# A decoder block on eight cores: state-space drives as float32 products on 64 array rows, a reordered lead-in, and the second row's attention work moved

### Which function is being tuned?

```python
# state-space layer (b = 16, L = 64, 1024 channels d, 16 states n)
x, gate = split(hidden @ W_in.T)
x = silu(causal_conv4(x) + conv_b)
ts, Bm, Cm = (rms(part) for part in split(x @ W_x.T, [32, 16, 16]))
dt = softplus(ts @ W_dt.T + b_dt)
A = -exp(A_log)
def step(state, t):                        # state: b x d x n
    dA = exp(dt[t][..., None] * A)
    state = state * dA + (dt[t] * x[t])[..., None] * Bm[t][:, None, :]
    y = einsum('bdn,bn->bd', state, Cm[t])
out = ((y + x * D) * silu(gate)) @ W_out.T
# attention, 8 heads of 64
qh = softmax(Wq @ q, over channels of a head) * 64 ** -0.5
kh = softmax(Wk @ ctx, over positions);  vh = Wv @ ctx
context = einsum('bhdn,bhen->bhde', kh, vh)
out = normalise(Wo @ einsum('bhde,bhdn->bhen', context, qh) + bo) * g * 8
# feed-forward, 1792 wide
out = (silu(x @ gate_w.T) * (x @ up_w.T)) @ down_w.T
```

### Which lines change?

The drive of a unit becomes one float32 product on 64 of the 128 array rows, those of its batch row: the dt-times-x tile is transposed once for both batch rows and kept unsplit, and the B diagonals are one float32 tile of 128 x 1024 instead of four times as much in two parts. The two drives of a pair are issued one after the other, into four banks instead of three. The attention keeps one bank instead of two. In the lead-in only 8 of the 16 gate products stay ahead of the loop (the count per half is unchanged; the others are in steps 4 to 7), fewer of them stand ahead of the first scores and of dt, and the order on VectorE and ScalarE is another, with the first scan ahead of two of the score maxima. The decays run a pair further ahead. The second batch row's context products and matrices go to steps 34 and later, the last matrix behind the first queries; the product by C of the last unit goes to VectorE. In the query stage the sums and reciprocals run one tile behind instead of two.

```diff
-DRIVES, ERING = 3, 4
-SUM_LAG, GATED_LAG, BACK_LAG, COPY_LAG, OUT_LAG = 2, 3, 6, 7, 8
+DRING, SRING, PRING, QRING, YRING = 4, 4, 3, 4, 4
+DRIVES, ERING = 4, 4
+SUM_LAG, GATED_LAG, BACK_LAG, COPY_LAG, OUT_LAG = 2, 3, 6, 7, 9
...
-PIECES = 2 * 2 * KC
+PIECES = 2 * KC
...
-READY_STEP, KEY_STEP = {1: 7}, {0: 1, 1: 14}
+READY_STEP, KEY_STEP = {1: 11}, {0: 1, 1: 17}
...
+LATE = {"ctx": 6, "mat": 7}
+
+DU_STEP, TURN_STEP, COPY_STEP = -7, -6, -5
 
...
-            if (j > 0 or name not in ("ready", "key"))
-            and (READY_STEP if name == "ready" else KEY_STEP)[j] + after == step]
+            if (j > 0 or name not in ("ready", "key")) and (j, engine, name) != (1, "dve", "mat")
+            and (j, engine, name, c) != (1, "pe", "mat", 1)
+            and (READY_STEP if name == "ready" else KEY_STEP)[j] + after + j * LATE.get(name, 0) == step]
...
-        drive_ps, y_ps, out_ps, att_ps, prep_ps = [bank[0], bank[1], bank[3]], bank[2], bank[4], bank[5:7], bank[7]
+        drive_ps = [bank[0], bank[1], bank[3], bank[5]]
+        y_ps, out_ps, att_ps, prep_ps = bank[2], bank[4], bank[6], bank[7]
...
+        gate_ps = [att_ps, out_ps]
+        lead_ps = [bank[2], bank[3], bank[5], bank[2]]
 
...
-        diag_hi, diag_lo = lb("diag_hi", [P, BC, NS, L], F32R), lb("diag_lo", [P, BC, NS, L], F32R)
+        diag, b_tok = lb("diag", [P, NS, L]), lb("b_tok", [P, NS])
...
-            def diagonals(b, g):
-                pool.wait_ge(b_lo_done, 1)
+            def diagonals(g):
+                pool.wait_ge(b_done, 1)
                 states = slice(g * GS, (g + 1) * GS)
-                for part, diag in ((b_hi, diag_hi), (b_lo, diag_lo)):
-                    ins = pool.tensor_tensor(
-                        diag[:, b, states, :], two_eyes[:, :].unsqueeze(1).to_broadcast([P, GS, L]),
-                        part[:, b, states].unsqueeze(2).to_broadcast([P, GS, L]), ALU.mult)
-                ins.then_inc(diag_first, 1)
+                pool.tensor_tensor(diag[:, states, :], two_eyes[:, :].unsqueeze(1).to_broadcast([P, GS, L]),
+                                   b_tok[:, states].unsqueeze(2).to_broadcast([P, GS, L]),
+                                   ALU.mult).then_inc(diag_done, 1)
 
...
-            gate_exps(0)
             softplus(0)
             act.wait_ge(neg_done, 1)
             decays(0, 0)
-            du_high(0)
             decays(0, 1)
-            du_high(1)
             decays(1, 0)
+            copy_du(1)
             decays(1, 1)
+            gate_exps(0)
             softplus(1)
+            decays(2, 0)
+            decays(2, 1)
             for s in range(UNITS + COPY_LAG):
-                if s // 2 + 2 < UNITS // BC:
-                    decays(s // 2 + 2, s % 2)
+                if s // 2 + 3 < UNITS // BC:
+                    decays(s // 2 + 3, s % 2)
                 if s == 0:
-                    gate_exps(1)
-                if s == 1:
                     gate_sigmoids(0)
                 if s == 2:
                     softplus(2)
-                if s == 3:
-                    gate_sigmoids(1)
-                if s == 5:
+                if s == 6:
                     act.wait_ge(const_done, 2)
                     copy_ucat()
-                for d in chunk_at(s, HIGH_STEP):
-                    du_high(d)
+                if s == 8:
+                    gate_exps(1)
+                if s == 10:
+                    gate_sigmoids(1)
+                for d in chunk_at(s, COPY_STEP):
+                    copy_du(d)
...
+            def last_product():
+                u = UNITS - 1
+                d, g, b = unit(u)
+                dve.wait_ge(scan_done, UNITS)
+                dve.tensor_tensor(prod[:, u // BC % PRING, :, b, :], state[:, u % SRING, :, :],
+                                  c_all[:, g * GS:(g + 1) * GS, b, :], ALU.mult).then_inc(last_prod_done, 1)
+
             softplus(0)
             dt_times_x(0)
-            gate_bound(0)
+            dt_times_x(1)
+            copy_du(0)
             first_row_maximum(1)
-            du_low(0)
-            dt_times_x(1)
+            scan(0)
             first_row_maximum(2)
+            scan(1)
             first_row_maximum(3)
             dve.wait_ge(km_done, KC)
             dve.tensor_scalar(nkm[:, :], km[:, :], -1.0, None, ALU.mult).then_inc(nkm_done, 1)
-            scan(0)
-            diagonals(0, 1)
-            du_low(1)
-            scan(1)
             softplus(1)
             for s in range(UNITS + GATED_LAG):
                 if 2 <= s < UNITS:
                     scan(s)
+                if s == UNITS:
+                    last_product()
                 if s == 2:
-                    gate_bound(1)
+                    gate_bound(0)
                 if s == 3:
                     softplus(2)
                 if s == 4:
                     gate_silu(0)
-                if s == 5:
+                    dve.wait_ge(const_done, 2)
+                if s == 9:
+                    gate_bound(1)
+                if s == 11:
                     gate_silu(1)
...
+            for c in range(2):
+                keys("mat", 1, c)
...
                 if t < TILES:
                     query_maxima(t)
-                if 2 <= t < TILES + 2:
-                    query_sums(t - 2)
+                if 1 <= t < TILES + 1:
+                    query_sums(t - 1)
                 if t < TILES:
                     subtract_maxima(t)
-                if 2 <= t < TILES + 2:
-                    invert_sums(t - 2)
...
+                pe.transpose(prep_ps[:, 2 * P:3 * P], du[:, d % 2, :], ident[:, :]).then_inc(du_t_full, 1)
+
+            def drive(q):
+
+                d, g = q // NG, q % NG
+                if q == 1:
+                    pe.wait_ge(km_done, 3)
+                    pe.wait_ge(diag_done, NG)
+                if q == 0:
+                    pe.wait_ge(diag_done, 1)
+                if BC * (q + 1) > DRIVES:
+                    pe.wait_ge(scan_done, BC * (q + 1) - DRIVES)
+                if g == 0:
+                    pe.wait_ge(du_t_done, d + 1)
                 for b in range(BC):
-                    mm = pe.transpose(prep_ps[:, (2 + b) * P:(3 + b) * P],
-                                      du[:, d % 2, b, :, :].rearrange("p s l -> p (s l)"), ident[:, :])
-                mm.then_inc(du_t_full, 1)
-
-            def drive(u):
-
-                d, g, b = unit(u)
-                if u < DRIVES:
-                    pe.wait_ge(km_done, KC)
-                else:
-                    pe.wait_ge(scan_done, u - DRIVES + 1)
-                if u % CHUNK == 0:
-                    pe.wait_ge(du_t_done, d + 1)
-                if u < CHUNK:
-                    if (g, b) == (1, 0):
-                        pe.wait_ge(diag_rest, 1)
-                    else:
-                        pe.wait_ge(diag_first, g + b + 1)
-                to = drive_ps[u % DRIVES][:, :]
-                states = slice(g * GS, (g + 1) * GS)
-                pe.matmul(to, du_t[:, d % 4, b, :], diag_hi[:, b, states, :].rearrange("p n l -> p (n l)"),
-                          start=True, stop=False)
-                pe.matmul(to, du_t[:, d % 4, b, :], diag_lo[:, b, states, :].rearrange("p n l -> p (n l)"),
-                          start=False, stop=True).then_inc(drive_full, 1)
+                    half = slice(64 * b, 64 * b + 64)
+                    pe.matmul(drive_ps[(BC * q + b) % DRIVES][:, :], du_t[half, d % 4, :],
+                              diag[half, g * GS:(g + 1) * GS, :].rearrange("p n l -> p (n l)"),
+                              start=True, stop=True).then_inc(drive_full, 1)
 
...
+            ssm(PAIRS - 2)
             gate_pieces(0, 2)
-            ssm(PAIRS - 2)
-            gate_pieces(2, 5)
             ssm(PAIRS - 1)
-            gate_pieces(5, 8)
+            gate_pieces(2, 4)
             pe.wait_ge(const_done, 1)
             pe.wait_ge(sq_done, 1)
             pe.matmul(ssm_ps[0:64, P:2 * P], means[0:64, :], sq[0:64, :], start=True, stop=True).then_inc(mean_full, 1)
-            gate_pieces(8, 10)
-            pe.wait_ge(conv_step, PAIR_TAPS * PAIRS)
-            pe.wait_ge(cs_lo, 1)
-            for c in range(KC):
+
+            def first_row_scores(c):
+                if c == 0:
+                    pe.wait_ge(conv_step, PAIR_TAPS * PAIRS)
+                    pe.wait_ge(cs_lo, 1)
+                if c == 3:
+                    pe.wait_ge(km_done, 1)
                 pe.matmul(lead_ps[c][:, :], wk_hi[:, c * P:(c + 1) * P], cs[0][:, :], start=True,
                           stop=True).then_inc(lead_full, 1)
+
+            for c in range(3):
+                first_row_scores(c)
             need(pe, "wdt")
             pe.wait_ge(tst_done, 1)
             project_dt(0)
             pe.wait_ge(bcn_done, 1)
-            for b in range(BC):
-                mm = pe.matmul(ssm_ps[:, 2 * P + b * NS:2 * P + (b + 1) * NS],
```

(92 more changed lines are left out.)

73 lines of the change are left out of this document (26 added, 47 removed).

### What did one profiled run look like?

How to read it: one execution, slowest core, us unless ns; L and a number is a source line. 1 busy time by engine, 2 the same in 40 slices (tenths; PEclk the granted TensorE clock), 3 DMA queues, 4 the chain that set the end, 5 groups by cost and what they waited for, 6 DMA issues and landing times.

```text
span 180.2 us, 2798 instructions; the slowest of 8 cores (176.2 to 180.2 us)
## 1 busy us (share of the span) xinstructions
PE 138.9 (77%) x704; PEld 99.9 (55%) x704; DVE 104.3 (58%) x194; ACT 89.7 (50%) x248; POOL 71.6 (40%) x91
## 2 busy tenths in 40 slices
PE   0399798299559799695897997794597788999850
PEld 0398576157448556573773575361255544888730
DVE  0037727898575676879708279036997363355442
ACT  2025736189994976566558150011458645133701
POOL 6002206838675688181965528420356200000000
PEclk9999999955988999999699999999659999999998
DMA  5899803894199100000000000199999500000001
GB/s 132 224 320 357 289 17 107 238 377 127 51 347 347 74 0 0 4 4 0 0 0 0 0 4 0 51 318 336 286 332 340 238 0 0 4 0 2 0 0 58
DMA packets 5067, 22.44 MB, mean 124 GB/s; under 512 B 1563, under 2 KB 1819, under 8 KB 3900
## 3 DMA queue, kind: packets, MB, share of 16 engines
q1 hardware_dynamic: 4044, 11.15, 19.6%
q0 software_dynamic: 864, 11.01, 18.6%
q10 hardware_dynamic: 144, 0.10, 0.2%
HBM read 21.99 MB, written 0.27 MB: 124 GB/s over the span
## 4 chain that ended last, share of the span: by engine, by line
PE 48%; DVE 14%; issue 11%; ACT 10%; DMA 7%; POOL 5%; SPq 3%; DVEq 1%; ACTq 0%; POOLq 0%
PE bank L1216 7%; DMA wing<-in_w_gate_half 7%; PE bank L1001 5%; ACT decay L485 5%; DVE state L724 5%; PE bank L1065 4%; PE bank L1017 3%; PE bank L983 3%; POOL prod L365 3%; PE bank L940 3%; PE bank L1237 3%; SPq L249 3%; PE bank L1198 2%; PE bank L985 2%; PE bank L1164 2%
## 5 line engine op out<-in xcount | busy, mean ns | idle before, releaser
L365 POOL TENSOR_TENSOR prod<-state,c_all 128x512 f32<-128x512 f32 x32 | 41.4, 1310 | 24.3 <-DVE state L724 24.3
L485 ACT ACTIVATE decay<-dt,neg_a 128x126 f32<-128x126 f32 x128 | 39.5, 388 | 0.7 <-DVE dt L680 0.6
L724 DVE TENSOR_TENSOR_SCAN state<-decay,bank 128x512 f32<-128x512 f32 x32 | 38.0, 1211 | 1.4 <-PE bank L985 0.9
L983 PE MATMUL bank<-diag_hi,du_t 128*128 128x512 f32 x32 | 18.7, 584 | 13.0 <-DVE state L724 9.6
L1001 PE MATMUL bank<-ident,prod 128*128 128x128 f32 x128 | 18.4, 291 | 0.5 <-POOL prod L365 0.5
L983 PEld LDWEIGHTS bank<-diag_hi,du_t 128*128 128x128 f32 x32 | 6.9, 217 | 20.2 <-issue 19.8
L1001 PEld LDWEIGHTS bank<-ident,prod 128*128 128x128 f32 x128 | 16.2, 152 | 3.3 <-issue 2.5
L922 PE MATMUL bank<-xt,win 128*128 128x128 f32 x64 | 9.6, 320 | 7.4 <-DMA win<-in_w_x_half 7.4
L985 PE MATMUL bank<-diag_lo,du_t 128*128 128x512 f32 x32 | 14.5, 452 | 0.0
L639 DVE SCALAR_TENSOR_TENSOR xs<-bank,consts,xs 128x126 f32<-128x126 f32 (+2 forms) x24 | 6.5, 338 | 13.6 <-ACT xs L425 13.6
L403 POOL TENSOR_TENSOR eq<-xq,qr 128x512 f32<-128x512 f32 x8 | 8.3, 1042 | 13.0 <-DVE qr L833 13.0
(11 more groups left out here) (167 smaller groups left out, 276.7 us busy)
## 6 DMA issues: line engine op xcount, KB each, us to landing
gw<-in_gate_w POOLq DMA_DIRECT2D x2, 1792.0 KB, 12.4
uw<-in_up_w POOLq DMA_DIRECT2D x2, 1792.0 KB, 13.7
dw<-in_down_w POOLq DMA_DIRECT2D x2, 1792.0 KB, 22.1
win<-in_w_x_half SPq DMA_DIRECT2D x4, 512.0 KB, 8.6
wing<-in_w_gate_half SPq DMA_DIRECT2D x2, 1024.0 KB, 14.0
wout<-in_w_out SPq DMA_DIRECT2D x1, 2048.0 KB, 9.2
c_all<-c_mem SPq DMA_DIRECT2D x2, 512.0 KB, 4.3
gs_bc<-in_gate_s SPq DMA_DIRECT2D x1, 896.0 KB, 14.6
```

What stands on the lines that cost most here:

```text
L365: pool.tensor_tensor(prod[:, u // BC % PRING, :, b, :], state[:, u % SRING, :, :], c_all[:, g * GS:(g + 1) * GS, b, :], ALU.mult).then_inc ...
L485: ins = act.activation(decay[:, q % DRING, :, n, 1:L], dt[:, d, :].rearrange("p (b l) -> p b l", b=BC)[:, :, 1:L], ACT.Exp, scale=neg_a[:, ...
L724: dve.tensor_tensor_scan(state[:, u % SRING, :, :].rearrange("p n l -> p (n l)"), decay[:, q % DRING, b, :, :].rearrange("p n l -> p (n l) ...
L983: pe.matmul(to, du_t[:, d % 4, b, :], diag_hi[:, b, states, :].rearrange("p n l -> p (n l)"), start=True, stop=False)
```

### How long did it take before?

| quantity | before |
|---|---|
| time, median of 3 runs (lowest to highest) | 181.09 us (180.34 to 182.42) |
| the profiled execution's own time, and span of its slowest core (core 3) | 181.78 us, 180.2 us |
| spans of the 8 cores | 176.2 to 180.2 us |
| mean granted TensorE clock of core 3 | 0.929 of full speed |
| busy of the span: TensorE, VectorE, ScalarE, GpSimd | 138.9 us (77%), 104.3 us (58%), 89.7 us (50%), 71.6 us (40%) |
| chain that ended last, by engine | TensorE 48%, VectorE 14%, issue 11%, ScalarE 10%, DMA 7%, GpSimd 5% |

### What was predicted before the run?

TensorE, then VectorE, was taken to bound the time before the first scan, and no engine to be full inside the scans. 181 - 6.5 (lead-in) - 1 (scans) + 2.5 (end) = 176 us, range 171 to 181.

### Did it help?

New time over old: 1.089, so slower.

The kernel became slower: 197.12 us median (196.56 to 197.8) against 180.81 us for the kernel before on the same chip, a ratio of 1.089 with a 95% interval of 1.080 to 1.097. Forecast were 176 us and a gain.

A forecast was written before the change was run, and what follows sets the result against it.

The forecast's parts named there:

- Lead-in: Ahead of the first scan: 2.5 us before dt and 4 us behind it, so scans start about 6.5 us earlier.
- Drives: In the scans: a float32 pair takes 1.08 us against 0.92 us; sixteen pairs cost 2.5 us more.
- The rival by which the halves do not overlap: Drives 0.9 us each, 16 pairs 14 us more, TensorE binds the scans, about 188 us; slower by over 1% 0.08.
- The scans: Scan loop: TensorE about 2 us heavier, VectorE over 3 us lighter; 0 to 2 us gained, counted as 1.
- The end: Behind the last sums: context products ahead of the last output product and the last matrix lose about 2.5 us.
- The shorter lag of the query sums: Query stage: returns half of the 2 us for which the last matrix holds VectorE.
- the last matrix: In front of the query maxima: holds VectorE 2 us, of which the shorter lag returns half.

### Why was the prediction wrong?

The prediction said 176 us, a gain of 5 us; measured were 197.1 us against 180.8. The main cause is the place of the paired float32 drives in TensorE's program. Before the change a single drive stood first in each step and waited for that step's scan. A pair needs two free banks; first in the even step it waits for the scan of the odd step that follows, in front of gate products, key scores and the sum over states. VectorE, in order too, waits for those before it scans on: a circle. With the pair alone moved to the end of its step, and every product kept, the kernel took 185.1 us, 12.0 us less; with the sum over states put ahead of it as well, 184.0 us, and the scans took 76.2 us, against 75.8 us before the change and 91.5 us in the changed kernel. Whether single drives in the same four banks would do without the circle was not run.

- Lead-in: forecast 6.5 us earlier, from fewer gate products ahead of dt and a shorter list on VectorE. Right in its size and mostly in its parts: the first scan starts at 30.7 us instead of 36.4, 5.7 us earlier; 1.4 us of that came ahead of the first dt-times-x product, where 2.5 were counted, and 4.3 us behind it, where 4 were. But the sum kept this lead to the end, and it did not last: the eleventh scan starts at 62.6 us, against 62.7 before, and at 60.1 to 62.0 us in the three reordered kernels (pair last, sum first, both).
- Drives: forecast 1.08 us a pair against 0.92, since the two row halves overlap. Right: 1.06 us in the chain. The rival by which the halves do not overlap, with 0.9 us a drive, did not come about; the time was slower for another reason.
- The scans: forecast a gain of 0 to 2 us, as a balance of busy time, TensorE 2 us heavier and VectorE over 3 us lighter. This is the step that failed: they became 15.6 us longer. The balance itself came out: at the same mean clock, 0.89, TensorE was busy 65.2 us in the scans of the kernel with pair and sum moved, 1.4 us more than before the change, and VectorE is busy 3.7 us less in the changed kernel. It left out where each product stands in the order: TensorE's waits for scans in front of the drives rose from 9.6 to 17.3 us, VectorE's for the sums it gates from 10.9 to 22.7 us, and for key scores from 0.4 to 6.3 us.
- That loss has two parts. From the first scan to the eleventh the eight cores take 31.5 to 32.5 us instead of 24.8 to 26.4, and here the lead of the lead-in goes: on the slowest cores it was 4.1 us at the fourth scan (39.2 us instead of 43.4) and gone by the eighth (56.5 instead of 55.9), where VectorE waited 6.7 us for a sum behind four gate products and the value product. The order explains a part of this only: with pair and sum moved this stretch still takes 28.6 to 29.3 us. With the sum alone moved, the slowest core reached the eighth scan at 49.5 us and then waited 7.8 us for the second half of the gate, whose products the change had postponed into the scans; no run took these products out, so their share is not shown. The second part, from the eleventh scan to the end of the last, takes 55.6 to 59.7 us instead of 47.9 to 49.5, and it is the pair's place in full: with the pair last it takes 47.7 to 47.8 us on every core.
- The attention's one remaining bank: in the scans TensorE waited 2.2 us in all in front of the attention's products until VectorE or ScalarE had finished with the one before, so this is a small part at most.
- Load and clock as the cause: with the drives' operands rounded to one pass, the pair cost 0.5 us, less than before the change, and the kernel still took 195.3 us. The load of the drives is not the main reason. The lower clock has a part on the slowest core, where it is 0.50 from 93 to 104 us, behind a stretch in which TensorE was busy 2.6 of 4.3 us. But core 0, which has the full clock there, needs 88.2 us for its scans against 73.0 before, 15.2 us more, and 76.0 us with the pair last: the loss and its cure are as large without this drop. Behind the eleventh scan core 0 has the full clock in both kernels and still needs 55.6 us instead of 47.9. Up to it the mean clock was 0.74 instead of 0.82; what that cost was not measured apart.
- The end: forecast a loss of 2.5 us. Mis-sized: the slowest core lost 1.8 us behind the last scan and 4.3 us in the query stage. The shorter lag of the query sums was forecast to return 1 us and costs 1.5 to 2.2 us (with the lag of two put back the query stage took 32.9 us instead of 34.4, and the kernel 195.5 us), since VectorE then waits for each tile's exponential and a tile takes 2.11 us instead of 1.85. Most of the rest is the last matrix: VectorE waits 2.40 us for TensorE's product of it and starts the first query maximum 3.6 us after the first queries, where it was 1.3 us; with the matrix back in the scans, core 0 needed 2.3 us less from the warm-up products to the feed-forward network. What the 1.8 us behind the last scan are is argued, not shown: the context products now stand ahead of the last output products, as forecast, and take 3.4 us there.
- The second row's late work as such is no loss here: put back into the scan steps it made the kernel 199.5 us, no faster in any reading (0.9% slower by the ratios, whose intervals overlap).

Two terms of the sum were near, a small one had the wrong sign, and the largest was never in it.

What is left at 184.0 us, some 2 us above the kernel before, adds up on the slowest cores: the first scan comes 5.6 us earlier, the scans take 0.4 us more, what stands behind them up to the queries 2.6 us more, and the query stage 4.3 us more. This was not taken further.

### What carries over to other kernels?

Where engines wait for each other in order, a balance of busy times says little: write down what each wait on one engine holds up behind it, and whether the other engine needs exactly that. An operation that fills several buffers at once waits for the latest of them, so put it behind the work that is ready, not in front; here that was worth 12 us of 197 with no work removed. A list of waits says where an engine stood, not what the wait costs: VectorE's longest waits, for the sums, were still 20.4 us of 22.7 in the kernel that gained these 12 us, and moving the sums themselves gave 5.6 us. And a lead won ahead of a loop counts only if the time some steps into the loop is earlier too: here 5.7 us at the first scan were nothing at the eleventh.

### What did the runs show of the hardware?

- Two float32 products of 64 x 512 on the two halves of the array's rows, with one set of weights each, took 1.06 to 1.13 us together at the full clock and 2.08 us at 1.2 GHz, where two of 128 rows (the context products) took 1.72 to 1.79 us at the full clock. Rounded to float32r, as one instruction each instead of two, such a pair took 0.50 us. The Trainium skill, page "TensorE: Matmul & The Clock Gate", section "The mechanism", states that products on different row groups of the array overlap, a few ns apart. By that rule a pair should take little more than one product (half of 1.79 us, an estimate of 0.9 us from the row), and the trace agrees in kind, with 0.2 us more.
- TensorE's matmuls ended in the order of the program in every stretch that was read, and a ready one never passed a waiting one: this is what closes the circle. The Trainium skill, page "PSUM — Partial Sum Buffer", section "Engine vs sequencer instructions", says that the queues of ScalarE and VectorE are strictly first in, first out, and that matmuls start and complete in program order. One place of the changed kernel agrees: VectorE stood 3.64 us in front of a gated product although its next scan had its drive ready, and then TensorE 1.68 us in front of a pair that needed that scan.
- Less work came with a lower clock. With one-pass drives the slowest core's TensorE was busy 64.6 of 90 us and its mean granted clock in that stretch was 0.73, against 0.81 in the changed kernel (69.4 of 91.5 us) and 0.89 with pair and sum reordered, where TensorE was busy 65.2 of 76.2 us. Over the whole span the medians of the two dies were 0.86 and 0.88, against 0.89 and 0.90 in the changed kernel. The cores of one execution differ: core 5 of the one-pass kernel had 0.86 in its scans.
